# Turning gathered softmax maxima round: by TensorE and a ScalarE copy, or by DMAs of single values

### What is the reference?

```python
h = _L0_tok_ref(x, ...)                       # rms_norm(emb[x]) @ proj.T, rms_norm
h = h + _L0_attn_ref(_layernorm(h), ...)      # 16 heads, causal
h = h + _L0_ffn_ref(_layernorm(h), ...)       # relu(h @ up)**2 @ down + (h @ expert) * top-2 sum, layer norm
# in attention:
scores = jnp.einsum('bhtd,bhsd->bhts', q, k) * scale
probs = jax.nn.softmax(scores + causal, axis=-1)
```

### What does the change do?

For the groups after the first, the two products with an identity (`max_rows_turned`) and ScalarE's copy to `mcol` are gone. SyncE writes `tok_max` straight from `mrow`, one DMA for each tile of 128 tokens, in which every 4-byte value is a run of its own in DRAM. The gather that refills a slot of `mrow` now waits for the write that read it, and the first product with the expert weights no longer waits for ScalarE's copy.

```diff
-        mcol = sb("mcol", [HEADS, GT], F32)
...
             def write_max(a):
-                sp.wait_ge(s_mtc, a + 1)
-                sp.dma_start(tok_max[a], mcol[:, :]).then_inc(s_mw, 16)
-                sp.wait_ge(s_mw, 16 * a)
+
+                slot = (a % 2) * TILES
+                for j in range(TILES):
+                    sp.wait_ge(s_mg[slot + j], 16 * (a // 2 + 1))
+                    sp.dma_start(tok_max[a, :, j * P:(j + 1) * P].rearrange("h p -> p h"), mrow[:, slot + j, :],
+                                 allow_slow_non_contiguous=True).then_inc(s_mw, 16)
+                sp.wait_ge(s_mw, 16 * TILES * a)
...
-                    need(pool, s_mt, a - 1)
+                    need(pool, s_mw, 16 * TILES * (a - 2))
...
-            def max_columns(a, ps=psX):
-                act.wait_ge(s_mt, a + 1)
-                if a == 0:
-                    copy(mT[:, :], ps[:, 0:GT]).then_inc(s_mtc, 1)
-                else:
-                    need(act, s_mw, 16 * (a - 1))
-                    copy(mcol[:, :], ps[0:HEADS, 0:GT]).then_inc(s_mtc, 1)
+            def first_max_columns():
+                act.wait_ge(s_mt, 1)
+                copy(mT[:, :], psX[:, 0:GT]).then_inc(s_mtc, 1)
...
-            def max_rows_turned(a, ps=psX):
-                for j in range(TILES):
-                    slot = (a % 2) * TILES + j
-                    pe.wait_ge(s_mg[slot], 16 * (a // 2 + 1))
-                    last = nc.tensor.transpose(ps[0:HEADS, j * P:(j + 1) * P], mrow[:, slot, :], ident[:, :])
-                last.then_inc(s_mt, 1)
...
             def expert_product(j, g):
-                if j == 0 and g + 2 < GROUPS:
-                    pe.wait_ge(s_mtc, g + 3)
-                elif j == 0:
+                if j == 0:
                     pe.wait_ge(s_xl, g * TILES + 1)
...
                     if more and i == 3:
-                        if a + 1 < GROUPS:
-                            pe.wait_ge(s_xl, g * TILES + 1)
-                            max_rows_turned(a + 1)
                         score_next(6, a)
```

More of the change, by code:

```diff
@@ L663, in _ @@
             piece_high(1)
-            max_columns(0)
+            first_max_columns()
             for i in range(PAIRS):
                 exps(i, 0)
-                if i == 5:
-                    max_columns(1)
             inverse_sums(0, 0)
@@ L705, in _ @@
                     if more and i == 3:
-                        if a + 1 < GROUPS:
-                            max_columns(a + 1)
                         exps(6, a)
@@ L1356, in _ @@
                 score(i, 0, alone_bank[i % 4])
-                if i == 6:
-                    max_rows_turned(1, psX)
             pe.wait_ge(s_val, 1)
```

### What does the profiler show before the change?

How to read it: one execution, slowest core, us unless ns; L and a number is a source line. 1 busy time by engine, 2 the same in 40 slices (tenths; PEclk the granted TensorE clock), 3 DMA queues, 4 the chain that set the end, 5 groups by cost and what they waited for, 6 DMA issues and landing times.

```text
span 576.3 us, 10392 instructions
## 1 busy us (share of the span) xinstructions
PE 532.1 (92%) x4188; PEld 346.6 (60%) x4188; DVE 349.6 (61%) x625; ACT 267.2 (46%) x437; POOL 244.8 (42%) x223
## 2 busy tenths in 40 slices
PE   6868765799999999999989999999999998999994
PEld 3645543455666667656766576657756665566661
DVE  6897887977794358535763458345934585354214
ACT  2495337574465235723555155524552365233221
POOL 2403264645575437445544545444734473020001
PEclk8888987889999999999999999999999999999998
DMA  8977311020123012110212022201220121000100
GB/s 280 411 279 239 112 49 41 23 76 1 40 73 109 4 38 74 68 45 20 75 56 76 1 70 78 77 0 56 88 79 1 38 75 38 1 0 1 38 1 36
DMA packets 20799, 41.31 MB, mean 72 GB/s; under 512 B 3616, under 2 KB 3984, under 8 KB 20112
## 3 DMA queue, kind: packets, MB, share of 16 engines
q1 hardware_dynamic: 18384, 35.28, 17.9%
q0 software_dynamic: 1792, 4.33, 2.7%
q10 hardware_dynamic: 576, 1.05, 0.6%
HBM read 35.03 MB, written 5.62 MB: 71 GB/s over the span
## 4 chain that ended last, share of the span: by engine, by line
PE 74%; DVE 13%; ACT 4%; issue 4%; DMA 3%; POOL 1%; DVEq 0%; SPq 0%; POOLq 0%; ACTq 0%
PE bank L1310 25%; PE bank L1325 25%; PE bank L1344 7%; PE bank L1279 6%; PE bank L1230 4%; DVE fin L995 2%; DVE rz L900 1%; PE bank L1106 1%; PE bank L1149 1%; DVE stage L884 1%; DMA mrow<-max_rows,idm 1%; ACT sqr L651 1%; ACT sq_hl L531 1%; DVE lnz L898 1%; DMA max_rows<-stage 1%
## 5 line engine op out<-in xcount | busy, mean ns | idle before, releaser
L953 DVE TENSOR_TENSOR sq_hl<-sqr,sq_hl 128x512 f16<-128x512 f32 x64 | 52.9, 827 | 109.7 <-ACT sq_hl L531 109.6
L426 POOL TENSOR_TENSOR ph<-stage,ph 128x512 f16<-128x512 f32 x56 | 68.8, 1229 | 107.0 <-ACT stage L617 106.5
L644 ACT ACTIVATE relu<-bank 128x512 f32<-128x512 f32 x64 | 38.1, 595 | 138.6 <-PE bank L1310 138.6
L1310 PE MATMUL bank<-xt,up_raw 128*128 128x256 f16 x768 | 89.1, 273 | 0.0
L419 POOL TENSOR_TENSOR stage<-lnc,stage 128x512 f32<-128x512 f32 x56 | 74.8, 1351 | 23.0 <-DVE yt_hl L906 14.5
L1310 PEld LDWEIGHTS bank<-xt,up_raw 128*128 128x128 f16 x768 | 74.6, 98 | 10.9 <-issue 1.5
L1325 PE MATMUL bank<-dn_raw,sq_hl 128*128 128x512 f16 x288 | 68.5, 389 | 0.1
L1325 PE MATMUL bank<-up_raw,sq_hl 128*128 128x512 f16 x288 | 68.1, 387 | 0.0
L616 ACT ACTIVATE ph<-stage 128x512 f16<-128x512 f32 x56 | 35.0, 625 | 59.3 <-DVE stage L884 58.8
L884 DVE SCALAR_TENSOR_TENSOR stage<-bank,inv,stage 128x512 f32<-128x512 f32 x56 | 41.7, 745 | 22.9 <-PE bank L1230 22.9
L1230 PE MATMUL bank<-oht,sc_hl 128*128 128x256 f16 x256 | 40.3, 279 | 13.5 <-DVE stage L884 13.0
(11 more groups left out here) (241 smaller groups left out, 761.7 us busy)
## 6 DMA issues: line engine op xcount, KB each, us to landing
stage<-tok_max SPq DMA_DIRECT2D x56, 256.0 KB, 3.3
up_raw<-in_up SPq DMA_DIRECT2D x4, 1024.0 KB, 15.4
dn_raw<-in_down SPq DMA_DIRECT2D x2, 2048.0 KB, 15.6
out_rows<-fin SPq DMA_DIRECT2D x14, 256.0 KB, 2.0
ex_raw<-in_proj_t ACTq DMA_DIRECT2D x4, 256.0 KB, 4.9
dn_raw<-in_wq SPq DMA_DIRECT2D x1, 1024.0 KB, 8.2
dn_raw<-in_wk SPq DMA_DIRECT2D x1, 1024.0 KB, 10.9
ph<-in_wv SPq DMA_DIRECT2D x1, 1024.0 KB, 13.0
```

The costliest lines, as they stand in the source:

```text
L426: nc.gpsimd.tensor_tensor(ph[:, 1, pr, :], stage[:, i % STAGES], ph[:, 0, pr, :], ALU.subtract).then_inc(s_pl, 1)
L644: nc.scalar.activation(relu[:, n % 2], psU[n % 2][:, :], ACT.Relu, scale=2.0 ** -(XSHIFT + RSHIFT)).then_inc(s_relu, 1)
L953: nc.vector.tensor_tensor(sq_hl[:, n % RING, 1], sqr[:, n % 2], sq_hl[:, n % RING, 0], ALU.subtract).then_inc(s_sl, 1)
L1310: last = mm(psU[n % 2][:, half_ * GT:(half_ + 1) * GT], up_w(k, c // 4, h, w), xt[:, g % 2, b, k, :], start=k == 0 and h == b, stop=k == K ...
```

### How fast was the old version?

| What | Value |
|---|---|
| Median of 3 runs | 578.86 us (578.17 to 581.19) |
| The profiled execution: its own time / its span | 578.41 us / 576.3 us |
| TensorE matmul busy | 532.1 us, 92% of the span |
| VectorE / ScalarE / GpSimd busy | 349.6 / 267.2 / 244.8 us |
| Chain that ended last, by engine | PE 74%, DVE 13%, ACT 4%, issue 4%, DMA 3%, POOL 1% |
| DMA packets, of them under 512 B | 20,799, 3,616 |
| Mean granted TensorE clock | 0.97 of full speed |

### Did it help?

Run time went up by 4.2%.

The changed kernel takes 604.78 us (median of 7 runs, 600.43 to 614.64) against 578.86 us before: slower by 4.2%, ratio 1.042 (95% interval 1.039 to 1.045). The ratio compares means and leaves out two of the seven runs of the changed kernel (610.05 and 614.64 us), which were over 1.5% above its fastest; the kernel before had seven runs too by then, 575.30 to 582.35 us, with the same median. The profiled execution took 614.64 us, above the median by 10 us, so single rows are read from it, and the time of each group from a second profile of the same kernel (608.79 us), further down. In it TensorE is PE at L1298 to L1330 for what stood at L1310 to L1344.

What follows compares the result with a forecast made beforehand. The prediction took TensorE, busy 92% of the span, to bound the kernel. 579 before, plus 13 for the first group, plus 4 for later groups, minus 2 for removed work, gave 594 us, range 583 to 620.

Steps and rivals of the forecast that it cites:

- TensorE bounds the kernel and the removed work was in the shadow of waits: Steady stage: the removed products fill time TensorE would have waited for VectorE anyway; removing them gains under 2 us in all.
- The price of a value, 65 ns on each of 16 engines, so 17 us a write: DMA write of a group's maxima: 256 single values on each engine at 65 ns, estimated from two loads, about 17 us.
- The first group, 12 to 13 us: First group: write queued behind weight loads, so late loads delay GpSimd's first row scale, then VectorE and TensorE, 12 to 13 us.
- The later groups, "0 to 1 us for each of six groups": Steady stage: write from 296 to near 315 us, loads back a few us later, GpSimd wanting them at 317.7; 0 to 1 us each.
- a higher price per value: Upper end of the range: at 100 ns a value each later group would lose some 3 us too.

### Why the direction was right and the later groups were priced wrong

The cause of the slower time is the number of separate runs that the DMA engines have to move: 28,672 single values of 4 bytes (7 groups of 4,096). With the write of the first of these groups alone made of single values the kernel lost 8.0 us (586.65 against 578.70 us), with those of the six later groups alone 13.9 us (592.59). That the number of runs does it, and not the bytes, was seen in the kernel before with traffic that nothing waits for: six groups of single values cost 20.9 us (599.60 us), the same bytes in runs of 64 bytes nothing (577.57 us). That loss went mostly by another path, as 19.2 us of it were one wait of TensorE for a delayed gather, which no product of the changed kernel waits for. So it shows what single values do to other transfers, and not how large the loss of the change has to be. Beside this, the removed products and copies do not show.

- **TensorE bounds the kernel and the removed work was in the shadow of waits: not contradicted.** The two products a group ran ahead of a 1.58 us wait of TensorE for VectorE. No run took the products away without adding the values, so the size of this gain, expected under 2 us, was not measured.
- **The price of a value, 65 ns on each of 16 engines, so 17 us a write: too low.** A later group's write took 22.3 us from issue to the load behind it (322.14 to 344.48 us), 87 ns for each of 256 values an engine. In the Trainium skill, "DMA: Bandwidth & Descriptors", section "Rules for kernel authors", a non-contiguous last dimension becomes one descriptor for each element; the count of packets agrees, 28,784 more of them under 512 bytes.
- **The first group, 12 to 13 us: the mechanism right, the sum too high.** The forecast had late loads hold up GpSimd's first row scale, and VectorE and TensorE behind it. The write ended at 75.6 us (forecast 77), the first row scale came at 81.8 (forecast 82.5), and VectorE and TensorE stood 10 us behind it. But with this one write done by values and all others as before, the kernel lost 8.0 us. Computing the first row scales ahead of the waiting subtractions brought the changed kernel from 604.8 to 598.5 us, so most of the loss goes by the path named.
- **The later groups, "0 to 1 us for each of six groups": this is the step that failed.** With the first group done by TensorE and the six later ones by values, the kernel took 592.59 us, 13.9 more than before, 2.3 a group. The forecast looked only at who waits for the written maxima. That this wait costs little was right: with the row scales moved ahead of the subtractions that wait for the maxima, nothing was gained (606.59 us; the same move in the kernel before cost 1.7 us). What it left out is what the values do to work that does not depend on them. TensorE stops, mostly for 1 to 3 us a group, amid the short 32-column products of the attention, with nothing to wait for, which the trace before shows at none of these products; behind the longer gaps the granted clock is mostly at its lower level, 1.2 GHz, for some microseconds, and 24 products that took 2.79 us take up to 4.46. In the second profile of the changed kernel the stretch of these products makes 19.4 of the 22 us that five groups lost (the sixth had no gap and lost nothing); the gaps alone are 9.9 us in it, and 10.7 in the first profile. With only the six later groups by values it makes 10.6 of the 11.0 us by which that profile is longer than before. That the loss lies there is read from traces; no run took the gaps away and left the values.
- **Why TensorE stops is not settled.** Its instruction packets are the suspect: one that took 1.1 us before took 8.4 us among the values. The Trainium skill, "Runtime: NRT & Kernel Launch", section "Instruction fetch mechanics", has instructions come in blocks of 16 KiB by a DMA queue of the engine's own, the next one fetched while the last is executed, at a cost that is mostly hidden. The page of the profile agrees on the size (33 packets, 0.54 MB), and before the change the cost is hidden; whether 8.4 us is still hidden is the question. For it speaks that in four of the six groups of the first profile the gap lies inside a slow packet (in the first later group 138.8 to 140.4 us, the packet from 132.9 to 141.2). Against it speaks that in the two others the gap ends before the packet is recorded (gaps to 272.9 and 338.1 us, packets from 273.9 and 340.7 us), that in the second profile a packet of 6.2 us (from 131.1 us) passed with no gap, and that traffic put 4 us ahead of the products slowed packets too and made no gap (581.77 us). No run gave TensorE its instructions early.
- **The rest.** The two parts measured singly make 21.9 us of 25.9; the last 4 us are within what the intervals of three comparisons leave, or come from the two together.

The time forecast was 594 us with 583 to 620; the measured 604.78 lies inside only because the upper end had allowed a higher price per value, for a reason (late loads) that is not the one found. That the range held is in part luck.

### What carries over to other kernels?

Count a transfer's separate runs, not its bytes: a write of 4,096 single 4-byte values occupied the DMA engines for over 20 us, and the gathers, long rows and instruction packets beside it were slower, also those issued on other queues. Two small products with an identity and a small copy in the shadow of a wait cost nothing that showed here; a DMA that looks free because nobody waits for it yet is not. Where slow traffic can't be avoided, put it where no near need follows (behind the loads, it cost 0.3%), and keep short work that others need ahead of instructions of the same engine that wait for slow transfers: for the first row scales this gave back 6 us, in the later groups, whose loss lay elsewhere, nothing.

### What did the runs show of the hardware?

- A DMA of 2,048 single values and its twin take 22.3 us (busy share of the DMA engines 0.81 in the mean from 324 to 343 us), where the same 16 KB in sixteen rows land in 1.4 us.
- Queues do not protect from each other: with values on ScalarE's queue, a gather on GpSimd's took 21 us in place of 2.5, and a write on SyncE's 17 in place of 1.4. In the Trainium skill, "DMA: Bandwidth & Descriptors", section "Issuing engines are not separate DMA queues", the queues of all issuing engines run on the same 16 DMA engines; these rows agree.
- TensorE can stand for up to 2.7 us in a burst of short products with no semaphore to wait for while such traffic runs, and its granted clock can fall behind such a gap (behind one of 1.8 us: 1.00 up to 203 us, 0.81 in the mean of the next 2 us, 0.62 in the 3.5 us after these).
